# Layer 1's experts in sorted blocks of 128 slots, in fp32, with the output summed by token row

## The chip, the cores and the metric

The kernel runs on one core of one Trainium2 chip. The metric is the device time of one execution in microseconds (us). Each of the core's engines works through its own list of instructions in order and waits on semaphores that the others raise: PE (TensorE: matrix products and transposes), DVE (VectorE), ACT (ScalarE), POOL (GpSimd, which here mainly issues indirect DMAs) and SP, which only issues DMAs.

## The reference, cut to what matters

Two transformer layers over 2048 tokens (4 sequences of 512) of width 256. Each layer normalises its input and adds to it an attention and a mixture of experts. Layer 1 has a gated linear attention (a recurrence along each sequence), and 8 experts of hidden width 176, of which each token uses 2, beside a shared expert of width 352:

```python
x = x + _L0_attn_ref(xn, ...) + _L0_ffn_ref(xn, ...)   # layer 0: 32 experts, 8 a token
xn = _layernorm(x, axis=-1)
# _L1_attn_ref: q = silu(xn Wq') / 4, k = sigmoid(xn Wk'), g = log_sigmoid(-k)
S = jnp.exp(g_t)[:, :, None] * S + k_t[:, :, None] * v_t[:, None, :]
o_t = jnp.einsum('bk,bkv->bv', q_t, S)
go = o @ Wog.T + x @ Wig.T
rms = o * jax.lax.rsqrt(jnp.mean(o * o, axis=-1, keepdims=True) + EPS) * g_weight
return rms * go * jax.nn.sigmoid(go)
# _L1_ffn_ref: two of 8 experts a token, by a softmax over 8 logits
g = jnp.einsum('th,nfh->ntf', h, gate_w)
u = jnp.einsum('th,nfh->ntf', h, up_w)
e = jnp.einsum('ntf,nhf->nth', jax.nn.silu(g) * u, down_w)
routed = jnp.einsum('nth,tn->th', e, wmat)
shared = jax.nn.silu(sg) * su @ sh_down_w.T
```

## The kernel before, in words

The tokens lie in 16 tiles of 128, in two halves of 8 tiles, and all sits in on-chip memory but the sorted rows and the experts' down weights. The program has three stretches.

*Up to some 356 us*: layer norm, layer 0's shared expert, its routing, its linear attention. DVE works out for each of a token's 8 experts a slot in a sorted list, and POOL writes the token rows into that list in DRAM with 128 indirect DMAs (L543, `xg<-tok`, 128 rows each, 64 a half).

*Some 356 to 886 us*: layer 0's routed experts. A half's list is cut into `NB` = 95 blocks of 128 slots, each for one expert, so there are 190 blocks. In a step of the loop over blocks PE does, for a block, two transposes of the loaded rows (`block_turn`, L808), the gate and up product (`block_up`, L824: two matmuls of 352 columns), two transposes of the hidden values (L835) and the down product (`block_down`, L845); ACT does the silu (L1199, one a block) and two copies out of PSUM, DVE the product with the up half (L1628) and a copy (L1621). The program interleaves neighbouring blocks. SP's queue loads each block's rows (`xb`, 4 buffers) and down weights (`wd`, 3 buffers) and stores its output rows into a list `yg` in DRAM. It also loads the gate and up weights in four pieces, two of them at block steps 4 and 10. When all blocks of a half are stored, POOL fetches the outputs back by token with 64 indirect DMAs into a ring of 6 buffers (L554, `yk<-yg`), and DVE adds each, times its routing weight, to the token rows `acc` (L1637, "combine"). For half 0 there is one combine a block step, from step 103; from step 167 on, `prepare(0, ...)` normalises half 0 for layer 1 and routes it.

*From 886 us*: layer 1's experts as 56 units. A unit is one of 14 tiles of 128 hidden features (8 experts of 176 and the shared 352, side by side) for one block of 512 tokens: all experts are computed for all tokens, and a product with a selector (L1040, the first instruction of a unit on PE) spreads each token's routing weights over the features. Products are exact enough through `three` (L872 to L874): weights and values are split into a high and a low part in the fast format fp32r, and three products of 512 columns add up. A unit has 18 of them. The splitting takes ACT casts and DVE and POOL subtractions. Beside the units run the 64 combines of half 1's layer 0 outputs, `COMBINE1` = 5 a unit; then `prepare(1, ...)`; then the recurrence of the attention, in steps at fixed units: two products for q and k (`KQ_AT`), the decays on DVE, 16 chunks, the mean square, and the gated output. The output is kept by feature, and POOL adds it to `acc`.

Of the kernel before, what the change touches and what calls it, by code (L numbers as in the profile page):

```python
# [15 lines left out]
P = 128  # L16
# [26 lines left out]
ALL_BLOCKS = 2 * NB  # L43
# [50 lines left out]
SPLIT1_AT = NB + 72


# [9 lines left out]
def build(nc, x_nat, w_attn, sh_gu, sh_dn, wgu0, wdn0, vecs, rows, consts, w_gla, moe1, expand1, out_t):  # L108
    with ExitStack() as ctx:
# [39 lines left out]
        xn_hi = main("xn_hi", [P, KD, T], F32R)  # L149
        xn_lo = main("xn_lo", [P, KD, T], F32R)  # L150
# [12 lines left out]
        table = small("table", [1, 2, 96], I32)  # L163
        score1 = small("score1", [P, NT, E1])
# [6 lines left out]
        comb = small("comb", [P, NT, KC1])  # L171
        wide1 = small("wide1", [P, 2, HT * G1 * G1])

# [53 lines left out]
        w_raw = late("w_raw", [P, 2, 3 * D])  # L227
        e_raw = late("e_raw", [P, 2, P])
        e_sel = late("e_sel", [P, 2, P], F32R)
        w_gu_hi = late("w_gu_hi", [P, 2, 2 * D], F32R)  # L230
        w_gu_lo = late("w_gu_lo", [P, 2, 2 * D], F32R)
        w_dn_hi = late("w_dn_hi", [P, 2, D], F32R)
        w_dn_lo = late("w_dn_lo", [P, 2, D], F32R)
        gate = late("gate", [P, 2, BLK])
        h_hi = late("h_hi", [P, 2, BLK], F32R)
        h_lo = late("h_lo", [P, 2, BLK], F32R)
        kq_at = W_AT + 32768
        kq = region(kq_at, HI_AT)
        kq_hi = kq("kq_hi", [P, KD, 2, BATCH, P], F32R)
        kq_lo = kq("kq_lo", [P, KD, 2, BATCH, P], F32R)  # L240
        gla = region(kq_at, HI_AT)
        q_bd = gla("q_bd", [P, NCH, BATCH, CH])
        k_bd = gla("k_bd", [P, NCH, BATCH, CH])
        e_bd = gla("e_bd", [P, NCH, BATCH, CH])
        og_hi = gla("og_hi", [P, KD, 2 * D], F32R)
        og_lo = gla("og_lo", [P, KD, 2 * D], F32R)
        rec_q = gla("rec_q", [P, SEQ])
        rec_k = gla("rec_k", [P, SEQ])
        run = gla("run", [P, SEQ])
        x_chunk = gla("x_chunk", [P, 2, KD, BATCH, CH])  # L250
        sc = gla("sc", [P, 2, P])
        ke = gla("ke", [P, 2, P])
        v_nat = gla("v_nat", [P, 2, D])
        s_st = gla("s_st", [P, 2, D])
        a_hi = gla("a_hi", [P, KD, 2, BLK], F32R)
        free_sp = region(SP_AT, WD_AT)
        a_lo = free_sp("a_lo", [P, KD, 2, BLK], F32R)
        std = free_sp("std", [P, 2, BLK])
        w1_raw = region(WD_AT, YK_AT)("w1_raw", [P, KD, 2 * HEAD + 2 * D])
        og_gate = w1_raw[:].rearrange("p k n -> p (k n)")[:, 0:KD * BLK].rearrange("p (k n) -> p k n", k=KD)  # L260
        turned = region(TOK_AT, W_AT)("turned", [P, QUARTERS, 2, D])
        free_tok = region(TOK_AT, W_AT)
        square = free_tok("square", [P, 2, KD, BLK])
        comb_t = free_tok("comb_t", [KC1, T], F32R)


        xg = [nc.dram_tensor(f"xg{h}", (SLOTS, D), F32).ap() for h in range(2)]
        yg = [nc.dram_tensor(f"yg{h}", (SLOTS, D), F32).ap() for h in range(2)]


# [143 lines left out]
        def _(sp):  # L414
# [64 lines left out]
            for g in range(4):  # L479
                block_rows(g)  # L480
# [1499 lines left out]
```

## Time and profile before

| what | value |
|---|---|
| time, median of 3 runs | 1304.95 us (1303.08 to 1321.61) |
| profiled execution, time | 1307.17 us |
| profiled execution, span of the instructions | 1305.4 us |
| PE busy | 82% of the span |
| DVE, ACT, POOL busy | 41%, 29%, 24% |
| granted TensorE clock, mean | 0.903 of full |

The profile is of one execution, whose own time is 1.8 us over its span and 2.2 us over the median. "Busy" counts the time in which an engine has an instruction running; "remote" as the releaser of a wait is the profile's word for another core or a queue that it doesn't know (this kernel has one core), and "issue" for waiting on nothing that it shows.

### The profile page before, as it was taken

What the parts mean: (1) busy time and instruction counts of PE and PEld (TensorE: products, weight loads), DVE (VectorE), ACT (ScalarE), POOL (GpSimd) and SP (SyncE); (2) the same over time, 40 slices, a digit from 0 to 9 for tenths busy, and PEclk for the clock granted to TensorE, in tenths of its full rate; (3) what the DMA queues carried; (4) which work ended last, traced back from release to release, by engine and by line L of the source; (5) the groups of instructions that cost most, each with busy time, mean ns of one, the idle gap of its engine ahead of it and who ended that gap; (6) DMA issues with size and microseconds to landing.
All of it is one profiled execution on the core that took longest, in us unless ns stands there. A gap on an engine that the chain in (4) does not pass through costs nothing.

```text
span 1305.4 us, 17210 instructions
## 1 busy us (share of the span) xinstructions
PE 1072.3 (82%) x4648; PEld 764.4 (59%) x4648; DVE 538.1 (41%) x1355; ACT 384.6 (29%) x963; POOL 316.9 (24%) x327
## 2 busy tenths in 40 slices
PE   5941630678678999999999999997588998999995
PEld 4720410345555666766667676665356776888773
DVE  6520200276312232323244444345478548444443
ACT  2200000111122333333333333542124433444521
POOL 3177577100000000000233331205567110000112
PEclk9875765788788999999999999998779999999999
DMA  9994122000075555555577777354332101001001
GB/s 359 372 374 178 71 103 103 26 1 1 23 257 179 175 177 170 179 171 177 176 223 225 228 228 213 105 160 136 98 97 78 34 30 32 32 26 37 25 17 49
DMA packets 100189, 174.37 MB, mean 134 GB/s; under 512 B 13782, under 2 KB 64946, under 8 KB 99458
## 3 DMA queue, kind: packets, MB, share of 16 engines
q1 hardware_dynamic: 87810, 139.69, 32.6%
q0 software_dynamic: 12288, 33.57, 8.3%
q8 instruction: 44, 0.72, 0.2%
q14 instruction: 47, 0.39, 0.1%
HBM read 104.52 MB, written 68.68 MB: 133 GB/s over the span
## 4 chain that ended last, share of the span: by engine, by line
PE 67%; another core or an unknown queue 11%; issue 10%; DVE 3%; DMA 3%; ACT 2%; SPq 1%; POOL 1%; POOLq 0%; DVEq 0%; ACTq 0%
PE banks L824 17%; PE banks L845 12%; PE banks L872 6%; PE banks L874 5%; PE banks L873 5%; PE banks L808 3%; PE banks L835 3%; DMA xb<-xg 3%; PE banks L745 2%; PE banks L1040 2%; PE banks L798 1%; PE banks L679 1%; PE banks L753 1%; PE banks L646 1%
## 5 line engine op out<-in xcount | busy, mean ns | idle before, releaser
L824 PE MATMUL banks<-wgu,xt 128*128 x760 | 302.0, 480 | 1.4 <-issue 0.8
L554 POOL DMA_INDIRECT yk<-yg,slot_idx x128 | 124.6, 974 | 588.3 <-issue 407.8
L845 PE MATMUL banks<-wd,ht 88*128 88x256 f32 x760 | 199.3, 385 | 6.3 <-DVE ht L1621 3.2
L1621 DVE COPY ht<-banks 88x256 f32<-88x256 f32 x190 | 79.9, 421 | 231.7 <-PE banks L835 208.0
L543 POOL DMA_INDIRECT xg<-tok,slot_idx x128 | 124.9, 976 | 84.7 <-DVE slot_idx L1464 42.1
L845 PEld LDWEIGHTS banks<-wd,ht 88*128 88x128 f32 x760 | 131.6, 193 | 18.5 <-DVE ht L1621 4.4
L824 PEld LDWEIGHTS banks<-wgu,xt 128*128 128x128 f32 x760 | 121.1, 194 | 34.0 <-issue 23.4
L1199 ACT ACTIVATE sg<-banks 128x176 f32<-128x176 f32 x190 | 60.4, 318 | 215.0 <-PE banks L824 179.1
L1628 DVE TENSOR_TENSOR hid<-sg,banks 128x176 f32<-128x176 f32 x190 | 64.2, 338 | 108.8 <-ACT sg L1199 104.6
L704 PE MATMUL banks<-shd,sh_t 128*128 128x256 f32 x96 | 30.8, 469 | 91.3 <-issue 87.8
L872 PE MATMUL banks<-xn_hi,w_gu_hi 128*128 128x512 f32 x224 | 102.7, 458 | 0.0
L1205 ACT COPY yb<-banks 128x256 f32<-128x256 f32 x190 | 70.8, 373 | 99.3 <-PE banks L845 98.3
L808 PEld LDWEIGHTS banks<-cst,xb 128*128 128x128 f32 x380 | 53.9, 144 | 72.0 <-issue 29.9
L874 PE MATMUL banks<-xn_hi,w_gu_lo 128*128 128x512 f32 x224 | 92.6, 413 | 0.0
L873 PE MATMUL banks<-xn_lo,w_gu_hi 128*128 128x512 f32 x224 | 92.1, 411 | 0.0
L808 PE MATMUL banks<-cst,xb 128*128 128x128 f32 x380 | 75.1, 280 | 18.1 <-DMA xb<-xg 17.6
L704 PEld LDWEIGHTS banks<-shd,sh_t 128*128 128x128 f32 x96 | 21.3, 230 | 101.3 <-issue 92.0
L835 PEld LDWEIGHTS banks<-cst,hid 128*88 128x88 f32 x380 | 47.0, 124 | 55.1 <-issue 34.5
L1192 ACT COPY xt<-banks 128x256 f32<-128x256 f32 x190 | 70.8, 373 | 27.4 <-PE banks L808 26.7
L835 PE MATMUL banks<-cst,hid 128*88 128x128 f32 x380 | 73.9, 277 | 0.0
L1848 DVE TENSOR_TENSOR gate<-gate,banks 128x512 f32<-128x512 f32 x56 | 38.4, 685 | 84.0 <-ACT gate L1312 77.3
L1637 DVE SCALAR_TENSOR_TENSOR acc<-yk,wk,acc 128x256 f32<-128x256 f32 x128 | 61.5, 481 | 10.4 <-DMA yk<-yg,slot_idx 5.6
(254 smaller groups left out, 1502.6 us busy)
## 6 DMA issues: line engine op xcount, KB each, us to landing
wd<-in_wdn SPq DMA_DIRECT2D x190, 176.0 KB
xg<-zeros SPq DMA_DIRECT2D x38, 640.0 KB
xb<-xg SPq DMA_DIRECT2D x190, 128.0 KB
yg<-yb SPq DMA_DIRECT2D x190, 128.0 KB
w_raw<-in_moe SPq DMA_DIRECT2D x28, 384.0 KB
wgu<-in_wgu SPq DMA_DIRECT2D x1, 4576.0 KB
wgu<-in_wgu SPq DMA_DIRECT2D x2, 2112.0 KB, 9.8
wgu<-in_wgu SPq DMA_DIRECT2D x1, 2464.0 KB, 11.8
```

The source lines that it names most:

```text
L543: pool.indirect_dma_start(xg[h], bass.IndirectOffsetOnAxis(ap=slot_idx[:, t, k:k + 1], axis=0), tok[:, t, :], None).then_inc(scat_in[s], 16)
L554: pool.indirect_dma_start(yk[:, n % YK_RING, :], None, yg[h], bass.IndirectOffsetOnAxis(ap=slot_idx[:, t, k:k + 1], axis=0))\
L808: mm = pe.transpose(bank[4][:, k * P:(k + 1) * P], xb[:, g % XB_RING, k * P:(k + 1) * P], eye)
L824: mm = pe.matmul(bank[2 + g % 2][:, 0:2 * F0], xt[:, g % 2, k, :], wgu[:, bass.ds(expert[0], 1), k, :].rearrange("p a n -> p (a n)"), star ...
L835: mm = pe.transpose(bank[6][0:FH, c * P:(c + 1) * P], hb_[:, g % 2, c * FH:(c + 1) * FH], eye)
L845: mm = pe.matmul(bank[7][:, 0:D], ht[:, g % 2, c, :], wd[:, g % WD_RING, c, :], start=c == 0, stop=c == 1, skip_group_check=True)
L872: pe.matmul(out, wh[wsl], mh[msl], start=start, stop=False, skip_group_check=True)
L873: pe.matmul(out, wh[wsl], ml[msl], start=False, stop=False, skip_group_check=True)
L874: return pe.matmul(out, wl[wsl], mh[msl], start=False, stop=stop, skip_group_check=True)
L1192: v.copy(xt[:, g % 2].rearrange("p k n -> p (k n)"), bank[4][:, 0:D])\
L1205: v.copy(yb[:, g % YB_RING, :], bank[7][:, 0:D]).then_inc(y_done, 1)
L1621: v.tensor_copy(ht[:, g % 2].rearrange("p c n -> p (c n)"), bank[6][0:FH, 0:D])\
```

## The change

Layer 1's experts become blocks in the same loop as layer 0's. The program makes one list of 268 blocks: the 190 of layer 0 (steps 0 to 189), then for each half of layer 1 16 shared blocks (two a tile of 128 tokens, one for each half of the 352 features; they read the normalised values directly, need no transposes of rows, no store and no fetch) and 23 routed blocks: steps 190 to 228 for half 0, 229 to 267 for half 1. All products are fp32; the fp32r parts, the selector product and the splitting go.

New or moved steps: slots and a block table for layer 1 (`PLACE_AT`, `TABLE_AT`); 16 scatters a half of the normalised rows (`rows_out1`); 16 fetches and combines a half for layer 1 (steps 233 to 248, one a step, and 268 to 275, two a step); half 1's layer 0 combines at steps 193 to 218, two or three a step; the attention's recurrence from step 227 (`RECUR_AT`): q and k at 227 and 228, decays 229 to 234, chunks 235 to 250, mean square 251 to 254, gated output 263 to 278. The last two thirds of that output come after the last block. The output is turned to token rows by PE and added by DVE. SP clears ten more pieces of DRAM near the start, loads the small weights of layer 1 at step 16 (1600 KB) and its gate and up weights at steps 163 and 169 (1408 KB each), and no longer loads `w_raw` tiles.

```diff
+for _h in range(2):
+    BLOCKS += [Block(1, _h, _b, False) for _b in range(2 * HT)] + [Block(1, _h, _b, True) for _b in range(NB1)]
...
+for _n in range(SCATTERS):
+    COMBINE_AT.setdefault(NB + 8 + _n, []).append(_n)
+    COMBINE_AT.setdefault(LAYER0_BLOCKS + 3 + _n * 2 // 5, []).append(SCATTERS + _n)
+for _n in range(SCATTERS1):
+    COMBINE_AT.setdefault(LAYER0_BLOCKS + SHARED1 + NB1 + 4 + _n, []).append(2 * SCATTERS + _n)
+    COMBINE_AT.setdefault(ALL_BLOCKS + _n // 2, []).append(2 * SCATTERS + SCATTERS1 + _n)
+PREP_AT = (NB + 8 + SCATTERS, LAYER0_BLOCKS + 3 + (SCATTERS - 1) * 2 // 5 + 1)
+RECUR_AT = PREP_AT[1] + LOGITS_AT + 2
...
+                if g == 16:
+                    sp.dma_start(shw1[:], sh_gu1).then_inc(shared1_in, 16)
+                    sp.dma_start(shd1[:], sh_dn1).then_inc(shared1_in, 16)
+                    sp.dma_start(w1_raw[:], w_gla).then_inc(gla_in, 16)
+                if g in (NB + 68, NB + 74):
+
+                    e = E1 // 2 * (NB + 68, NB + 74).index(g)
                     sp.wait_ge(gu_mm, NB + 64)
-                    load_tile(0, 0)
-                    load_tile(1, 1)
...
+                    sp.dma_start(wgu_1[:, e:e + E1 // 2], wgu1[:, e:e + E1 // 2]).then_inc(wgu1_in, 16)
...
+            def rows_out1(h):
+                pool.wait_ge(slots1_done, h + 1)
+                pool.wait_ge(fill1_in, 16 * 2 * -(-NB1 // FILL_ROWS))
+                for t in range(HT * h, HT * h + HT):
+                    for k in range(TOPK1):
+                        pool.indirect_dma_start(xg1[h], bass.IndirectOffsetOnAxis(ap=slot_idx1[:, t, k:k + 1], axis=0),
+                                                tok[:, t, :], None).then_inc(scat1_in[h], 16)
+
+            outputs_in(0, 0)
+            rows_out1(0)
+            outputs_in(0, 1)
...
+            rows_out1(1)
+            outputs_in(1, 0)
+            outputs_in(1, 1)
...
-                        mm = three(side[:], KQ, (everything, k, w, b, everything),
-                                   XN, (everything, k, blk(b)), b == 0 and k == 0, b == 3 and k == 1)
+                        mm = pe.matmul(bank[w][:], kq[:, k, w, b, :], xn[:, k, blk(b)],
+                                       start=b == 0 and k == 0, stop=b == 3 and k == 1, skip_group_check=True)
...
+            for g in range(END_AT):
+                nxt = BLOCKS[g + 1] if g + 1 < ALL_BLOCKS else None
+                if nxt:
+                    block_up(nxt, 0)
+                if g < ALL_BLOCKS:
+                    block_hidden_turn(BLOCKS[g])
+                if nxt:
+                    block_up(nxt, 1)
+                if g + 2 < ALL_BLOCKS and BLOCKS[g + 2].routed:
+                    block_turn(BLOCKS[g + 2])
+                steps(g, 0)
+                if g < ALL_BLOCKS:
+                    block_down(BLOCKS[g])
+                steps(g, 1)
...
+            def block_shared(k):
+                dve.wait_ge(d_mm, k.g + 1)
+                v.tensor_tensor(acc[:, k.tile, :], bank[7][:, 0:D], acc[:, k.tile, :], ALU.add).then_inc(sh1_added, 1)
...
+            def output_add(c, a):
+                dve.wait_ge(y1_tp, 2 * c + a + 1)
+                for j in range(2):
+                    t = 4 * c + 2 * a + j
+                    last = v.scalar_tensor_tensor(out=acc[:, t, :], in0=bank[5][:, j * D:(j + 1) * D],
+                                                  scalar=rms[:, t:t + 1], in1=acc[:, t, :],
+                                                  op0=ALU.mult, op1=ALU.add)
+                last.then_inc(y_turned, 1)
...
+            for g in range(END_AT):
+                if g < ALL_BLOCKS:
+                    block_hidden_turned(BLOCKS[g])
                 if g + 1 < ALL_BLOCKS:
-                    block_hidden(g + 1)
...
+                    block_hidden(BLOCKS[g + 1])
+                steps(g, 0)
+                for n in COMBINE_AT.get(g, ()):
+                    combine(n)
+                if g < ALL_BLOCKS and not BLOCKS[g].routed and BLOCKS[g].part == 1:
+                    block_shared(BLOCKS[g])
+                steps(g, 1)
```

The order of DVE around half 1's combines. Before, inside the units: `gate` and `h_lo` are the unit's own work, `acc<-yk` a combine, and BN_STATS takes the statistics of a finished tile.

```order
L1637 SCALAR_TENSOR_TENSOR acc<-yk,wk,acc 128x256 [waits combined,yk_in0]
L1637 SCALAR_TENSOR_TENSOR acc<-yk,wk,acc 128x256 [waits combined,yk_in1]
L1637 SCALAR_TENSOR_TENSOR acc<-yk,wk,acc 128x256 [waits combined,yk_in2]
L1637 SCALAR_TENSOR_TENSOR acc<-yk,wk,acc 128x256 [waits combined,yk_in3]
L1361 BN_STATS bn<-acc 128x6 [waits combined]
L1364 BN_AGGR mean_var<-bn 128x2 [waits chain]
L1637 SCALAR_TENSOR_TENSOR acc<-yk,wk,acc 128x256 [waits yk_in4]
L1848 TENSOR_TENSOR gate<-gate,banks 128x512 [waits cw_mm,silu_done]
L1852 TENSOR_TENSOR gate<-gate,banks 128x512 [waits weighted,up_mm]
L1728 TENSOR_TENSOR w_dn_lo<-w_raw,w_dn_hi 128x256 [waits down_mm,dn_hi_done]
L1863 TENSOR_TENSOR h_lo<-gate,h_hi 128x512 [waits down_mm,h_hi_done]
```

After, among the shared blocks of half 0: `ht` and `hid` are the block's copy and product, and `acc<-banks` adds a finished pair of shared blocks.

```order
L1495 COPY ht<-banks 88x256 [waits d_mm,ht_tp]
L1501 TENSOR_TENSOR hid<-sg,banks 128x176 [waits ht_tp,sg_done]
L1515 SCALAR_TENSOR_TENSOR acc<-yk,wk,acc 128x256 [waits combined,yk_in5]
L1515 SCALAR_TENSOR_TENSOR acc<-yk,wk,acc 128x256 [waits combined,yk_in0]
L1495 COPY ht<-banks 88x256 [waits d_mm,ht_tp]
L1501 TENSOR_TENSOR hid<-sg,banks 128x176 [waits ht_tp,sg_done]
L1515 SCALAR_TENSOR_TENSOR acc<-yk,wk,acc 128x256 [waits combined,yk_in1]
L1235 BN_STATS bn<-acc 128x6 [waits combined]
L1238 BN_AGGR mean_var<-bn 128x2 [waits chain]
L1515 SCALAR_TENSOR_TENSOR acc<-yk,wk,acc 128x256 [waits combined,yk_in2]
L1515 SCALAR_TENSOR_TENSOR acc<-yk,wk,acc 128x256 [waits combined,yk_in3]
L1506 TENSOR_TENSOR acc<-banks,acc 128x256 [waits d_mm]
```

Five combines stood between two groups of a unit's DVE work; now two or three stand between the copy and product of one block and those of the next.

The order of POOL after half 1's layer 0 outputs are fetched. Before (`kq_hi`, `e_bd`, `og_hi` are operands of the attention):

```order
L565 TENSOR_TENSOR xn_lo<-xn,xn_hi 128x2x256 [waits norm_hi]
L554 DMA yk<-yg,slot_idx 128x256 [waits y_st2,combined,y_st1,y_st0]
L554 DMA yk<-yg,slot_idx 128x256 [waits combined] x63
L574 MEMSET kq_hi 128x2048 [waits gu_mm]
L575 MEMSET kq_lo 128x2048
L576 MEMSET e_bd 128x2048
L578 CAST og_hi<-w_raw 128x1024 [waits gla_in]
```

After (L588 are the scatters of half 1's rows, the two L579 pairs the fetches of layer 1's outputs of half 0 and of half 1):

```order
L600 MEMSET s_st 128x256
L601 MEMSET kq 128x2048
L605 COPY kq<-w_raw 128x4x16 [waits pool_chain]
L605 COPY kq<-w_raw 128x4x16 x3
L588 DMA xg<-tok,slot_idx_84 2944x256 [waits fill1_in,slots1_done]
L588 DMA xg<-tok,slot_idx_84 2944x256 x15
L579 DMA yk<-yg,slot_idx_84 128x256 [waits y_st2,combined,y_st1,y_st0]
L579 DMA yk<-yg,slot_idx_84 128x256 [waits combined] x15
L579 DMA yk<-yg,slot_idx_84 128x256 [waits y_st2,combined,y_st1,y_st0]
L579 DMA yk<-yg,slot_idx_84 128x256 [waits combined] x15
```

The fetches of half 0's layer 1 outputs, which the combines of steps 233 to 248 wait for, stand behind the 16 scatters of half 1. Those wait for `slots1_done`, which DVE raises at step 232, just ahead of the first of these combines (steps 232 and 233 on DVE, after):

```order
L1593 MAX top_slot_83<-slot_77 128x8 x7
L1595 TENSOR_SCALAR slot_idx_84<-top_slot_83 128x16 [waits chain]
L1642 SCALAR_TENSOR_TENSOR rec_q<-rec_q,run 128x512
L1644 TENSOR_TENSOR rec_k<-rec_k,std 128x512
L1647 TENSOR_TENSOR std<-rec_k,run 128x512 [waits chain]
L1495 COPY ht<-banks 88x256 [waits d_mm,ht_tp]
L1501 TENSOR_TENSOR hid<-sg,banks 128x176 [waits ht_tp,sg_done]
L1515 SCALAR_TENSOR_TENSOR acc<-yk,wk_86,acc 128x256 [waits combined,yk_in2]
L1598 TENSOR_SCALAR is_end_81<-ends_79,cst 128x8
```

Before, the slots of layer 1 did not exist, and DVE had no combine at that place.

The end of PE's list, after (L970 and L973 are a gate product for 512 tokens, in two parts, L986 the turning of the output, L851 the last block's down product):

```order
L837 MATMUL banks<-cst,hid 88x128
L970 MATMUL banks<-xn,w_raw 128x512 [waits go_silu,o_done]
L970 MATMUL banks<-xn,w_raw 128x512
L973 MATMUL banks<-o_t,w_raw 128x512 x2
L851 MATMUL banks<-wd,ht 128x256 [waits y_done,sh1_added,wd_in1,ht_done]
L851 MATMUL banks<-wd,ht 128x256
L970 MATMUL banks<-xn,w_raw 128x512 [waits go_silu,o_done]
L970 MATMUL banks<-xn,w_raw 128x512
L973 MATMUL banks<-o_t,w_raw 128x512 x2
L986 MATMUL banks<-cst,square 128x128 [waits y_turned,y1_done]
L986 MATMUL banks<-cst,square 128x128 x3
L986 MATMUL banks<-cst,square 128x128 [waits y_turned,y1_done]
```

Behind the last down product stand five of the eight gate products and six of the eight turns, with no block work between them.

## Rows read from the trace of the kernel before

**Rows 1.** The page's first line.

```profile
span 1305.4 us, 17210 instructions
```

**Rows 2.** Single lines: engine, operation, count, duration ns min/median/max, first and last start.

```profile
L1199 ACT ACTIVATE sg<-banks x55: 317/318/319, 481.3 to 618.9; 128x176 f32<-128x176 f32 x55
...
L1040 PE MATMUL banks<-comb_t,e_sel x15: 489/489/489, 1116.0 to 1208.8; 17*128 17x512 f32 x15
...
L845 PE MATMUL banks<-wd,ht x12: 378/379/483, 881.5 to 886.5; 88*128 88x256 f32 x12
...
L554 POOL DMA_INDIRECT yk<-yg,slot_idx x64: 943/949/1420, 889.2 to 989.4; - x64
...
L1637 DVE SCALAR_TENSOR_TENSOR acc<-yk,wk,acc x64: 451/484/500, 893.4 to 992.8; 128x256 f32<-128x256 f32 x64
...
L554 POOL DMA_INDIRECT yk<-yg,slot_idx x6: 945/949/974, 626.4 to 632.7; - x6
...
L543 POOL DMA_INDIRECT xg<-tok,slot_idx x64: 970/974/988, 153.8 to 234.4; - x64
```

**Rows 3.** Timeline of PE, first instruction of two units: start us, us, instruction.

```profile
1062.61 0.50 PE L1040 MATMUL banks<-comb_t,e_sel 17*128 17x512 f32 x1
1067.35 0.50 PE L1040 MATMUL banks<-comb_t,e_sel 17*128 17x512 f32 x1
```

**Rows 4.** Busy time by stretch: us, each engine's busy us, granted clock, DMA.

```profile
75.00:142.00 67.00, 19.14 (x46) 11.61 (x44) 4.39 (x22) 1.89 (x4) 49.57 (x51) 0.61 0.63 233
...
886.60:993.20 106.60, 75.57 (x256) 54.65 (x255) 65.95 (x130) 23.72 (x49) 66.79 (x66) 0.81 0.38 112
```

**Rows 5.** Waits from 163 to 245, 886 to 1000, 620 to 645 us: total, times, longest.

```profile
ACT sh_t L1131 <- remote: 48.4, 3, 41.5
...
ACT gate L1312 <- remote: 30.3, 3, 12.1
...
DVE ht L1621 <- remote: 4.6, 1, 4.6
```

**Rows 6.** Timeline of POOL and ACT around 919 us: [idle before, releaser].

```profile
915.31 0.95 POOL L554 DMA_INDIRECT yk<-yg,slot_idx  x1 [0.30 <-issue]
923.47 0.94 POOL L554 DMA_INDIRECT yk<-yg,slot_idx  x1 [7.21 <-DVE acc L1637]
...
919.32 0.60 ACT L1312 ACTIVATE gate<-banks 128x512 f32<-128x512 f32 x1 [12.12 <-remote]
```

**Rows 7.** Timeline of ACT, the silu of single blocks.

```profile
381.01 0.32 ACT L1199 ACTIVATE sg<-banks 128x176 f32<-128x176 f32 x1 [1.15 <-PE banks L824]
392.83 0.32 ACT L1199 ACTIVATE sg<-banks 128x176 f32<-128x176 f32 x1 [2.40 <-PE banks L824]
395.67 0.32 ACT L1199 ACTIVATE sg<-banks 128x176 f32<-128x176 f32 x1 [1.03 <-PE banks L824]
...
810.01 0.32 ACT L1199 ACTIVATE sg<-banks 128x176 f32<-128x176 f32 x1 [1.03 <-PE banks L824]
815.66 0.32 ACT L1199 ACTIVATE sg<-banks 128x176 f32<-128x176 f32 x1 [2.16 <-PE banks L824]
...
850.04 0.32 ACT L1199 ACTIVATE sg<-banks 128x176 f32<-128x176 f32 x1
```

**Rows 8.** DMA issues of the page: count, KB each, us to landing.

```profile
w_raw<-in_moe SPq DMA_DIRECT2D x28, 384.0 KB
...
wgu<-in_wgu SPq DMA_DIRECT2D x1, 2464.0 KB, 11.8
```

**Rows 9.** Timeline of PE: in a block, and two fp32r products of a unit.

```profile
561.68 0.76 PE L824 MATMUL banks<-wgu,xt 128*128 x2
562.27 0.38 PE L808 MATMUL banks<-cst,xb 128*128 128x128 f32 x2
...
1150.34 0.40 PE L872 MATMUL banks<-xn_hi,w_gu_hi 128*128 128x512 f32 x1
1150.58 0.39 PE L873 MATMUL banks<-xn_lo,w_gu_hi 128*128 128x512 f32 x1
```

More of the change, by code:

```diff
@@ L260, in build @@
[L260 to L264, printed above, removed]
+        wgu_1 = late("wgu_1", [P, E1, KD, 2 * F0])
+        kq = late("kq", [P, KD, 2, BATCH, P])
+        q_bd = late("q_bd", [P, NCH, BATCH, CH])
+        k_bd = late("k_bd", [P, NCH, BATCH, CH])
@@ new lines, in steps @@
+            def steps(g, end):
+                for h in range(2):
+                    prepare(h, g - PREP_AT[h], end)
+                recur(g - RECUR_AT, end)
+            block_turn(BLOCKS[0])
+            block_turn(BLOCKS[1])
+            block_up(BLOCKS[0], 0)
+            block_up(BLOCKS[0], 1)
+            for g in range(END_AT):
[6 more added lines that the diff above has]
+                    block_up(nxt, 1)
+                if g + 2 < ALL_BLOCKS and BLOCKS[g + 2].routed:
+                    block_turn(BLOCKS[g + 2])
[3 more added lines that the diff above has]
+                steps(g, 1)
@@ new lines, in steps @@
+            def steps(g, end):
+                for h in range(2):
+                    prepare(h, g - PREP_AT[h], end)
+                recur(g - RECUR_AT, end)
+            block_turned(BLOCKS[0])
+            block_turned(BLOCKS[1])
+            block_silu(BLOCKS[0])
+            for g in range(END_AT):
+                if g + 1 < ALL_BLOCKS:
+                    block_silu(BLOCKS[g + 1])
+                if g + 2 < ALL_BLOCKS and BLOCKS[g + 2].routed:
+                    block_turned(BLOCKS[g + 2])
+                steps(g, 0)
+                if g < ALL_BLOCKS and BLOCKS[g].routed:
+                    block_result(BLOCKS[g])
+                steps(g, 1)
@@ L1639, in combine0 @@
-                last.then_inc(combined, 1)
-                if k == TOPK0 - 1:
+                v.scalar_tensor_tensor(out=acc[:, t, :], in0=yk[:, n % YK_RING, :],
+                                       scalar=(wk, wk1)[layer][:, t, k:k + 1], in1=acc[:, t, :],
+                                       op0=ALU.mult, op1=ALU.add).then_inc(combined, 1)
+                if layer == 0 and k == TOPK0 - 1:
                     dve.wait_ge(combined, n + 1)
@@ L1701, in prepare @@
+            def prepare(h, n, end):
+                if end == 0:
+                    return
                 if STD_AT <= n < STD_AT + 2:
@@ L1881, in _, with steps @@
-            sums(1)
-            for n in range(UNITS1, LAST_STEP + PREP1_AT):
-                beside_unit(n, 0)
-                beside_unit(n, 1)
+                    link(v.reciprocal(rms[:], rms[:]))
+                if OUT_AT <= n < LAST_STEP:
+                    c, part = divmod(n - OUT_AT, 4)
+                    if part < 2:
+                        output(c, part)
+                    else:
+                        output_add(c, part - 2)
+            def steps(g, end):
+                for h in range(2):
+                    prepare(h, g - PREP_AT[h], end)
+                recur(g - RECUR_AT, end)
```

1074 lines of the change are left out of this document (421 added, 653 removed).

## The prediction, made before the changed kernel had run

> **What bounds the kernel now.** I read the span first [rows 1], then single lines for the pace of each stretch, then the waits where the pace is broken. In the stretch of blocks the silu starts 55 times between 481.3 and 618.9 us [rows 2]: 54 steps of 2.55 us, PE's own work. In the stretch of units PE is the bound too: a unit with nothing beside it takes 1067.35 - 1062.61 = 4.74 us [rows 3], one with a chunk of the recurrence (1208.8 - 1116.0) / 14 = 6.63 us [rows 2], so a chunk costs 1.9 us. The pace breaks between 886.6 us, where the last block ends, and 993.2 us, where the last of half 1's 64 combines ends [rows 2, 4]: PE works 75.6 of 106.6 us, at a mean granted clock of 0.81.
>
> What breaks it is POOL. One gather after another takes (632.7 - 626.4) / 5 = 1.26 us [rows 2], 64 take 80 us, and the first combine comes 6.8 us after the last block. That alone makes 87 us. The other 20 us are three waits of ACT for a signal, 30.3 us together [rows 5], and rows 6 show how one ends: POOL runs out of free buffers at 916.3 us, ACT's signal comes 3 us later, and only then can DVE free a buffer. Such waits, up to 41.5 us long [rows 5], fill the two early stretches in which POOL issues 64 scatters without a pause; in the first PE has 19 us of work in 67 [rows 4]; six gathers in a row inside the block stream held DVE's copy for 4.6 us [rows 5]. So while POOL issues indirect DMAs back to back, the hand-over from PE to DVE and ACT comes late, until POOL pauses. Gathers that are paced one a block step do no harm.
>
> **The change, in order of time.** The raw saving is PE's: 56 units at 4.74 are 265 us, the 78 new blocks take 46 x 2.55 for the routed ones and, without the two row transposes (0.11 us each, by the fp32 pass below), 32 x 2.3 for the shared: 191 us. Of these 74 us I look for what is given back. I follow the span.
>
> *To the end of block 189, 886.6 us before.* SP's queue gets three large loads among the blocks and loses the two `w_raw` tiles. A load of 2464 KB [rows 8] cost its block and the next (395.67 - 381.01) - 2 x 2.55 = 9.6 us; the two tiles of 384 KB [rows 8] cost one step 815.66 - 810.01 - 2.55 = 3.1 us [rows 7]. On the line between these, 1408 KB cost 5.5 and 1600 KB 6.3 us: 5.5 + 5.5 + 6.3 - 3.1 = +14 (if each costs as little as the small one +6, if nearly as much as the large one +20). The ten clears near the start end long before SP's next wait is met, at 356 us: nothing.
> Then the 16 scatters of half 0's rows come at step 180, with no ring to pause them: 16 x 1.28 (L543 [rows 2]: 80.6 / 63) = 20.5 us back to back among running blocks. Six gathers, 7.3 us long, held DVE for 4.6, so 0.63 of the time: +13 (between 0, if the blocks get through, and 20). The preparation of half 0 itself loses the transposes of `acc` (16 of 0.11) and the splits on ACT, DVE and POOL, and gains the small products and DVE operations that find the slots: 0. End of block 189: 886.6 + 14 + 13 = 914.
>
> *Half 1's combines, to step 218.* PE's floor for 29 steps is 69 us, the gathers' floor is 87 as above. The stalls are the question. Before, a unit passed PE's results on twice for five combines and was caught three times, at (106.6 - 87) / 3 = 6.5 us each. A block passes them on twice as well (to ACT for the silu, to DVE for the copy), and there are two blocks to five combines. If the number of catches goes with the hand-overs there are six, 126 us; if it goes with the time POOL is busy, three, 107. I take the middle, 116, with ends of 87 (none) and 145 (nine). The end: 1030.
> Here the Trainium skill has a rule that speaks against this part. A gather in rows 2 takes 949 ns in the median beside the units and the same beside blocks, whose DVE copy out of PSUM runs every step. By the Trainium skill (SBUF — State Buffer, "Who interferes with whom") DVE's copies in their two-port mode lock GpSimd out for the whole instruction, and GpSimd then can't write the descriptors of its DMAs. By it each of some 26 copies could hold a gather back for as long as it lasts, by a DVE instruction of that size (L1637) 0.48 us, so 12 us more in this part; by the gathers' rows it is nothing, and I add nothing.
>
> *Steps 219 to 232.* Ten routed blocks and four shared are 35 us. The preparation of half 1 costs what that of half 0 did: nine steps from 810.01 to 850.04 are 40.0 us [rows 7], less nine plain ones 17.1, less the tiles' 3.1 and the transposes' 1.7: 12.3, now beside blocks instead of units. Slots and table: some 25 small dependent instructions on DVE, 3 us estimated. The products for q and k are now fp32: a pass of 352 columns takes (562.27 - 561.68) / 2 = 0.295 us [rows 9], so one of 512 takes 0.43, and 16 products of two passes take 13.8 us, where three fp32r products at 0.23 us [rows 9] took 11. Decays 2.5. Together 66.5; the end: 1096.
>
> *Step 233.* The first combine of layer 1 is in DVE's list one step behind the slots, but its gather is behind the 16 scatters on POOL. DVE does everything in order, so block 234's copy waits too, and PE with it. The wait: 20.5 us for the scatters and 4.2 from first gather to first combine (889.2 to 893.4 [rows 2]), less a step: +22.4. Nothing on the trace hides it, and nothing can shorten it but a faster scatter. The end of the stall: 1119.
>
> *Steps 233 to 267.* 12 shared and 23 routed blocks, 86 us; 16 chunks at 1.9, 30.4, and 4 more because a chunk's chain over ACT and DVE (some 4 us) no longer hides under a long unit; mean square 64 passes of 128 columns, 6.9; square root with its table load and reciprocal 4; the first three gate products 3 x 8 passes, 10.3; turns and decays 4. Together 146; the end of the last block: 1265.
>
> *The tail.* With no block to cover them stand five gate products (17.2 us), each pair followed by silu, product, turn, add, turn, add, which wait for each other: about 11.4 us for each of the last two blocks of 512 tokens. The last 16 gathers start 2.7 us after the last block as at 889.2 and take 20; two combines stand ahead of each step's add on DVE, so the second block of 512 is done some 14 us in. 14 + 2 x 11.4 + 2.5 for the last store: 39 (33 to 45). Before, units covered nearly all of this. The end: 1304.
>
> So the span goes from 1305.4 to about 1304, and the run, whose median is within 2.2 us of the profiled one, to **1303 us**: 74 us of PE time are saved, 27 given back by loads and scatters among layer 0's blocks, 9 in the combines, 22 at step 233, and the rest by longer fp32 products of the attention and an uncovered tail.
>
> **The rivals.** *Faster:* POOL's bursts don't catch the blocks. For it speaks that the bursts which starved PE most [rows 4, 5] lie in a stretch of other work, and that at 886 us POOL's own pace explains four fifths of the time. Then the combines take 87 and the scatters at step 180 cost 3: 29 + 10 less, about 1264. *Slower:* each hand-over is caught. The place is steps 193 to 218, the price 3 us after POOL's pause [rows 6] on top of 2.5 gathers, and it decides if it happens in more than every other block: nine catches make 145, with the burst at 180 at its full 20: 36 more, about 1339. Against it: in the trace one catch in four units. *No stall at 233:* it would need the gathers ahead of the scatters, which POOL's list excludes; the span would be 1282.
>
> **How the numbers follow.** Within 2% (1279 to 1331), which is about what a measurement of this kernel can tell from no change, lies the forecast with its own errors: 0.55. Faster, 0.26, if the first rival holds or the loads and the tail are both at their low ends as well. Slower, 0.19. The range from 1258 to 1342 leaves out the cases in which a rival comes with all the other terms at the same end.
>
> **What would show it.** Right: block steps of 2.55 us among routed blocks of layer 1; DVE waiting more than 20 us for `yk` at the first layer 1 combine, with scatters on POOL meanwhile; waits for signals from PE around the scatters at step 180; 105 to 127 us from the last layer 0 block to the last of half 1's combines; some 39 us behind the last block. Wrong: a steady step through the scatters, combines at 1.26 us each without a gap, or silu starts 5 us apart in the chunks. I would be most wrong if the hand-overs inside blocks behave differently under POOL's bursts than those of units.

## The result, and the profile after

| | before | after |
|---|---|---|
| time, median of 10 runs | 1312.31 us (1303.08 to 1322.47) | 1401.07 us (1386.70 to 1419.25) |
| profiled execution: time, span | 1307.17, 1305.4 us | 1406.80, 1404.7 us |
| ratio after / before | | 1.063 (95% interval 1.058 to 1.069) |

The changed kernel is 6% slower; 1303 us (1258 to 1342) was forecast. The ratios and their intervals leave out executions that ran in a slower state of the chip; the medians and ranges are of all of them.

The page of after, first line, PE's busy time, the chain that ended last, and PE's weight loads for the gate and up products (busy us, mean ns | idle before them):

```profile
span 1404.7 us, 17400 instructions
...
PE 1055.1 (75%) x4400; PEld 691.2 (49%) x4400; DVE 471.7 (34%) x1379; ACT 332.0 (24%) x921; POOL 328.1 (23%) x346
...
PE 65%; issue 13%; another core or an unknown queue 11%; DVE 6%; DMA 4%; ACT 1%; POOL 0%; SPq 0%; DVEq 0%; ACTq 0%; POOLq 0%
...
L827 PEld LDWEIGHTS banks<-wgu,xt 128*128 128x128 f32 x944 | 148.6, 196 | 181.2 <-issue 179.5
```

PE is busy for 17 us less than before, in a span that is 99 us longer (1305.4 to 1404.7). So PE got no more work; it stands idle more, and the last row says ahead of what: 179.5 us ahead of the gate and up products, with nothing that the profile could name as the releaser.

The silu of the block stream, single line, first and last start (compare the first row of [rows 2]):

```profile
L1131 ACT ACTIVATE sg<-banks x44: 317/317/318, 481.5 to 618.8; 128x176 f32<-128x176 f32 x44
```

43 steps in 137.3 us: 3.19 us a block, where it was 2.55. These are blocks of layer 0, whose products, data and schedule the change leaves as they were. The timeline of one step, PE, ACT and DVE (compare [rows 9]):

```profile
544.87 0.46 PE L827 MATMUL banks<-wgu,xt 128*128 x1
545.16 0.38 PE L794 MATMUL banks<-cst,xb 128*128 128x128 f32 x2
545.38 1.03 PE L851 MATMUL banks<-wd,ht 88*128 88x256 f32 x4
545.58 0.37 ACT L1125 COPY xt<-banks 128x256 f32<-128x256 f32 x1
545.71 0.34 DVE L1501 TENSOR_TENSOR hid<-sg,banks 128x176 f32<-128x176 f32 x1 [0.52 <-ACT sg L1131]
546.84 0.85 PE L827 MATMUL banks<-wgu,xt 128*128 x2 [0.43 <-issue]
```

The next block's rows (`xt`) and hidden values (`hid`) are ready at 545.95 and 546.05, the last matmul of the down product ends at 546.41, and the gate and up product starts at 546.84. What PE does in between stands on its sequencer (the rows of `PEldq`); the register read of after, single line:

```profile
L807 PEldq TENSOR_LOAD <-table x44: 296/298/324, 482.3 to 619.6; - x44
L807 PEldq FUSED_REGOPS  x44: 151/151/151, 482.6 to 619.9; - x44
```

This is the read of the block's expert number from `table` into a register, 0.30 us, and register arithmetic of 0.15 us, once a block. The kernel before has it too. The order of PE's list, shortened, shows the difference, before and then after:

```
L817 TENSOR_LOAD table
L817 ISA x2
L824 ISA [waits hid_done,xt_done]
L824 MATMUL banks<-wgu,xt 128x352

L807 TENSOR_LOAD table [waits xt_done,hid_done]
L807 ISA x2
L827 ISA
L827 MATMUL banks<-wgu,xt 128x352
```

Before, the read is ahead of the two waits and runs while PE still works on the block before. After, `block_up` waits first and reads then, so the read stands between the waits and the matmul in every routed block. In a step of the kernel before, the gate and up product starts before the down product has ended, at 546.01:

```profile
544.98 1.03 PE L845 MATMUL banks<-wd,ht 88*128 88x256 f32 x4
545.85 0.76 PE L824 MATMUL banks<-wgu,xt 128*128 x2
```

It starts 0.16 us ahead of that end before and 0.43 us behind it after: 0.59 us a step, of which the read and its arithmetic are 0.45. The moved read is a rearrangement of `block_up` that came with the change:

```diff
                if c == 0:
+                    if k.g >= 2:
+                        pe.wait_ge(hid_done, k.g - 1)
+                    if k.routed:
+                        pe.wait_ge(xt_done, k.n + 1)
...
-                    expert[0] = pe.value_load(table[0:1, h, b:b + 1], min_val=0, max_val=E0 - 1)
-                    pe.wait_ge(xt_done, g + 1)
-                    if g >= 2:
-                        pe.wait_ge(hid_done, g - 1)
...
+                        expert[0] = pe.value_load(table[0:1, k.half, k.b:k.b + 1], min_val=0, max_val=E0 - 1)
```

What the prediction looked for is there as well. The first combine of layer 1 on DVE at step 233, and POOL meanwhile (first and last scatter of half 1, first fetch):

```profile
1211.10 0.48 DVE L1515 SCALAR_TENSOR_TENSOR acc<-yk,wk,acc 128x256 f32<-128x256 f32 x1 [21.08 <-DMA yk<-yg,slot_idx]
...
1187.80 1.23 POOL L588 DMA_INDIRECT xg<-tok,slot_idx  x1 [67.49 <-DVE slot_idx L1595]
...
1207.05 0.96 POOL L588 DMA_INDIRECT xg<-tok,slot_idx  x1 [0.30 <-issue]
1208.31 0.98 POOL L579 DMA_INDIRECT yk<-yg,slot_idx  x1 [0.30 <-issue]
```

DVE waits 21.1 us, behind 16 scatters at 1.28 us. And the waits of 968 to 990 us, where half 0's 16 scatters run among blocks (total, times, longest; compare [rows 5]):

```profile
DVE ht L1495 <- remote: 14.9, 1, 14.9
...
ACT sg L1131 <- remote: 6.7, 1, 6.7
```

### The profile page after: what moved, and what is told of

Read it like the earlier page. It is cut to its first block, busy times and chain, and to the rows that moved or that the text cites. A ratio compares the mean times of both kernels' runs of the same rounds, so it can differ in the third digit from the quotient of the medians.

```text
span 1404.7 us, 17400 instructions
## 1 busy us (share of the span) xinstructions
PE 1055.1 (75%) x4400; PEld 691.2 (49%) x4400; DVE 471.7 (34%) x1379; ACT 332.0 (24%) x921; POOL 328.1 (23%) x346
## 4 chain that ended last, share of the span: by engine, by line
PE 65%; issue 13%; another core or an unknown queue 11%; DVE 6%; DMA 4%; ACT 1%; POOL 0%; SPq 0%; DVEq 0%; ACTq 0%; POOLq 0%
PE banks L827 24%; PE banks L851 16%; PE banks L837 4%; PE banks L794 4%; DMA xb<-xg 3%; PE banks L731 2%; PE banks L784 1%; PE banks L690 1%; PE banks L739 1%; PE banks L920 1%; PE banks L970 1%; PE banks L665 1%; PE banks L673 1%; PE banks L973 1%
## 5 line engine op out<-in xcount | busy, mean ns | idle before, releaser
L827 PE MATMUL banks<-wgu,xt 128*128 x944 | 390.8, 497 | 94.4 <-issue 92.2
L579 POOL DMA_INDIRECT yk<-yg,slot_idx x160 | 153.9, 962 | 807.6 <-issue 477.3
L851 PE MATMUL banks<-wd,ht 88*128 88x256 f32 x944 | 251.3, 389 | 14.5 <-DVE ht L1495 14.4
L1495 DVE COPY ht<-banks 88x256 f32<-88x256 f32 x268 | 112.7, 421 | 443.8 <-PE banks L837 324.8
L827 PEld LDWEIGHTS banks<-wgu,xt 128*128 128x128 f32 x944 | 148.6, 196 | 181.2 <-issue 179.5
L851 PEld LDWEIGHTS banks<-wd,ht 88*128 88x128 f32 x944 | 164.7, 194 | 34.4 <-DVE ht L1495 17.8
L565 POOL DMA_INDIRECT xg<-tok,slot_idx x128 | 123.0, 961 | 79.7 <-issue 37.0
L837 PE MATMUL banks<-cst,hid 128*88 128x128 f32 x536 | 106.4, 282 | 0.0
L794 PE MATMUL banks<-cst,xb 128*128 128x128 f32 x472 | 92.5, 279 | 14.5 <-DMA xb<-xg 13.9
L1515 DVE SCALAR_TENSOR_TENSOR acc<-yk,wk,acc 128x256 f32<-128x256 f32 x160 | 76.8, 480 | 33.6 <-DMA yk<-yg,slot_idx 29.2
L588 POOL DMA_INDIRECT xg<-tok,slot_idx x32 | 31.1, 972 | 151.2 <-DVE slot_idx L1595 142.1
L851 PE MATMUL banks<-shd,ht 88*128 88x256 f32 x128 | 40.9, 448 | 25.6 <-DVE ht L1495 17.4
L827 PE MATMUL banks<-shw,xn 128*128 128x352 f32 x128 | 54.2, 508 | 0.0
## 6 DMA issues: line engine op xcount, KB each, us to landing
wgu<-in_wgu SPq DMA_DIRECT2D x2, 2112.0 KB, 10.3
```

Source lines behind the costliest of these rows:

```text
L565: pool.indirect_dma_start(xg[h], bass.IndirectOffsetOnAxis(ap=slot_idx[:, t, k:k + 1], axis=0), tok[:, t, :], None).then_inc(scat_in[s], 16)
L579: pool.indirect_dma_start(yk[:, n % YK_RING, :], None, y, bass.IndirectOffsetOnAxis(ap=idx[:, t, k:k + 1], axis=0))\
L794: mm = pe.transpose(bank[4][:, c * P:(c + 1) * P], xb[:, k.n % XB_RING, c * P:(c + 1) * P], eye)
L827: mm = pe.matmul(bank[2 + k.g % 2][:, 0:2 * F0], rows_, weights, start=c == 0, stop=c == 1, skip_group_check=True)
L837: mm = pe.transpose(bank[6][0:FH, c * P:(c + 1) * P], hb_[:, k.g % 2, c * FH:(c + 1) * FH], eye)
L851: mm = pe.matmul(bank[7][:, 0:D], ht[:, k.g % 2, c, :], weights, start=start and c == 0, stop=c == 1 and (k.routed or k.part == 1), skip_g ...
```

## The experiments

The runs of one group were made on one chip, beside the kernel before, whose median there was 1314.99 (e1 to e3), 1309.61 (e4 to e7) and 1308.42 us (the last four). So the times of e1 and of e4 to e7 come from two chips, and differences of a few us between them say little.

**e1_early_load.** The changed kernel with the read ahead of the waits:

```diff
             def block_up(k, c):
+                if c == 0 and k.routed:
+                    if k.layer == 1 and k.b == 0:
+                        pe.wait_ge(table1_done, k.half + 1)
+                    expert[0] = pe.value_load((table, table1)[k.layer][0:1, k.half, k.b:k.b + 1], min_val=0,
+                                              max_val=(E0, E1)[k.layer] - 1)
                 if c == 0:
                     if k.g >= 2:
                         pe.wait_ge(hid_done, k.g - 1)
```

> The changed kernel with one edit: PE reads a block's expert number into its register ahead of the waits for the block's rows and hidden values, as the kernel before does, not behind them. Theory A: the read (0.30 us of loading and 0.17 of register work, on PE's sequencer) behind the waits is what stretched every routed block's step from 2.49 to 3.18 us. Then layer 0's steps go back to 2.49 to 2.55, 190 x 0.66 = 125 us, and the 46 routed blocks of layer 1 lose some 20 to 30 more where nothing else holds them: 1245 to 1285 us, below the kernel before. Rival B: the step is longer for another reason (where the tiles lie on chip, the list of blocks, more transfers): 1385 to 1410 us and steps of 3.18.

1290.85 us (1280.44 to 1300.38), ratio to before 0.980 (0.972 to 0.989): 110 us less than the changed kernel, by this edit alone. The silu, single line, and the weight loads for the gate and up products, whose wait of 179.5 us is now 61.0:

```profile
L1133 ACT ACTIVATE sg<-banks x55: 317/318/319, 480.2 to 619.5; 128x176 f32<-128x176 f32 x55
...
L829 PEld LDWEIGHTS banks<-wgu,xt 128*128 128x128 f32 x944 | 150.3, 197 | 64.0 <-issue 61.0
```

54 steps in 139.3 us, 2.58 us a block. Rival B falls. The time is 6 us above the expected range's end. In the traces layer 0's blocks give back 87.6 us (643.6 less 556.0), not 125, and the rest of the blocks 9.1, not 20 to 30. Plain steps are 0.61 us shorter, which would make 115 in layer 0; under loads, scatters and preparation less comes of it, since shorter steps have less slack: under the load of 2464 KB blocks 8 to 9 took 12.5 us here and 8.1 in the changed kernel. The rest of 0.03 us a block against before stays unexplained.

**e2_before_late_load.** The opposite edit in the kernel before:

```diff
-                    expert[0] = pe.value_load(table[0:1, h, b:b + 1], min_val=0, max_val=E0 - 1)
                     pe.wait_ge(xt_done, g + 1)
                     if g >= 2:
                         pe.wait_ge(hid_done, g - 1)
+                    expert[0] = pe.value_load(table[0:1, h, b:b + 1], min_val=0, max_val=E0 - 1)
```

> The kernel before with the opposite edit: PE's register read moved behind the two waits. Theory A: layer 0's block step goes from 2.49 to about 3.18 us, 190 steps give +115 to +130: 1420 to 1445 us. Rival B: no change, 1300 to 1320 us, and steps of 2.49.

1389.81 us (1386.35 to 1397.97), ratio 1.061 (1.054 to 1.067). The silu:

```profile
L1199 ACT ACTIVATE sg<-banks x45: 317/318/319, 482.2 to 619.2; 128x176 f32<-128x176 f32 x45
```

44 steps in 137.0 us, 3.11 us a block: the mechanism holds in the kernel before too. The size was put too high, +75 for +115 to +130. From the first silu to that of block 189 it is +80 (603.2 for 523.5): 0.56 us a step would give 106, and the loads and the preparation, which a slow step covers better, take 26 back. Blocks 8 to 9 took 11.8 us under the load of 2464 KB before [rows 7], 8.7 here.

**The prediction's own terms.** With e1 as a base they can be read. The table gives the time between the silu starts of blocks, in us (from each kernel's timeline of ACT; the last rows from the start of the span, and to its end). Blocks 24 to 96 are plain ones; the weights of layer 1 are loaded from 16 (in e7 and e9 from 24) and from 163 on; half 0's scatters run at 183 to 187, half 1's combines at 193 to 218, the first layer 1 combine stands at 233.

| blocks | before | after | e1 | e4 | e5 | e6 | e7 | e9 |
|---|---|---|---|---|---|---|---|---|
| 0 to 189 | 523.5 | 643.6 | 556.0 | 540.0 | 541.9 | 551.2 | 514.0 | 525.4 |
| 24 to 96 | 184.2 | 230.0 | 186.1 | 187.5 | 186.5 | 185.9 | 188.7 | 187.6 |
| 183 to 187 | | 28.2 | 26.7 | 27.1 | 10.3 | 26.6 | 10.2 | 27.1 |
| 189 to 219 | | 114.9 | 113.2 | 114.5 | 111.9 | 112.4 | 113.1 | 112.2 |
| 235 to 238 | | 39.3 | 37.6 | 39.1 | 35.7 | 14.7 | 15.4 | 14.5 |
| 238 to 245 | | 29.2 | 29.2 | 29.2 | 29.2 | 35.2 | 35.3 | 36.9 |
| first silu | 360.5 | 358.7 | 350.7 | 353.5 | 349.8 | 342.0 | 360.3 | 321.8 |
| after the last silu | | 52.9 | 51.0 | 50.4 | 49.9 | 51.0 | 51.3 | 52.9 |

**e3_combine_later.** e1, with `NB1 + 12` for `NB1 + 4` in `COMBINE_AT`: the first layer 1 combine at step 241.

> The first experiment's kernel, and the 16 combines of layer 1's half 0 start at step 241 instead of 233, when the 16 scatters on POOL should be over. Theory A: DVE's wait of 21.1 us for the first gather is a plain wait in its list, so it goes: 17 to 22 us less than the first experiment. Rival C: while POOL scatters without a pause, the hand-over from PE to DVE and ACT is late anyway and the blocks stand still with or without that combine: 0 to 8 us less, with waits for signals of 10 us and more at steps 233 to 240.

1284.91 us (1274.86 to 1312.02), ratio 0.972 (0.965 to 0.979), 6 us less than e1, which is within the spread of both; blocks 235 to 238 take 29.3 us for 37.6. DVE's wait of 21.1 us is gone and only 8 us are won. The waits of 1098 to 1130 us show what stands in its place:

```profile
DVE sc L1672 <- remote: 7.1, 1, 7.1
...
DVE s_st L1680 <- remote: 5.5, 1, 5.5
ACT o_t L1169 <- remote: 5.4, 1, 5.4
```

Rival C holds: under 16 scatters without a pause PE's results reach ACT and DVE late, combine or not. The waits are shorter than it said, 5 to 7 us and not 10 and more.

**e4_spread_loads.** e1, with the three loads in pieces (those at 163 alike, one expert a step):

```diff
-                if g == 16:
-                    sp.dma_start(shw1[:], sh_gu1).then_inc(shared1_in, 16)
-                    sp.dma_start(shd1[:], sh_dn1).then_inc(shared1_in, 16)
-                    sp.dma_start(w1_raw[:], w_gla).then_inc(gla_in, 16)
+                if 16 <= g < 20:
+                    a, c = divmod(g - 16, 2)
+                    sp.dma_start(shw1[:, a, c], sh_gu1[:, a, c]).then_inc(shared1_in, 16)
```

> The first experiment's kernel (early register read), with SP's three large loads of layer 1's weights cut into 14 pieces of 176 to 352 KB, one or two a step, at steps 16 to 21 and 163 to 170. Theory A: a large load stands ahead of the rows of the next blocks on SP's queue and the blocks wait for it; small pieces fit into the queue's slack. In the first experiment the three cost 8.1, 5.4 and 3.5 us, so 12 to 17 us less than the first experiment. Rival: the bytes cost the same whenever they are moved, since the queue has no slack: 0 to 3 us less, and steps of 3 us and more through the pieces.

1273.27 us (1263.02 to 1287.33), ratio 0.968 (0.961 to 0.976). Blocks 0 to 189 take 16.0 us less than in e1, as expected. The silu at the first load, e1 and then e4:

```profile
420.16 0.32 ACT L1133 ACTIVATE sg<-banks 128x176 f32<-128x176 f32 x1 [1.08 <-PE banks L829]
430.19 0.32 ACT L1133 ACTIVATE sg<-banks 128x176 f32<-128x176 f32 x1 [2.40 <-PE banks L829]
```

```profile
421.65 0.32 ACT L1135 ACTIVATE sg<-banks 128x176 f32<-128x176 f32 x1 [1.08 <-PE banks L831]
424.19 0.32 ACT L1135 ACTIVATE sg<-banks 128x176 f32<-128x176 f32 x1 [1.08 <-PE banks L831]
```

A step of 10.0 us in e1; in e4 the pieces pass at 2.54 us a step.

**e5_pace_scatters_0.** e1, with half 0's combines three in two steps, so that its scatters come earlier, and one scatter a step:

```diff
-    COMBINE_AT.setdefault(NB + 8 + _n, []).append(_n)
+    COMBINE_AT.setdefault(NB + 8 + _n * 2 // 3, []).append(_n)
...
+            paced = ([PREP_AT[0] + 16 + i for i in range(SCATTERS1)], None)
...
+                        if paced[h]:
+                            pool.wait_ge(gu_mm, paced[h][TOPK1 * (t - HT * h) + k])
```

> The first experiment's kernel, in which half 0's layer 0 combines come three in two steps (103 to 145), its preparation and routing 21 steps earlier, and POOL's 16 scatters of its rows one a block step (each waits for that step's gate and up product) where they came without a pause. Theory C: only indirect DMAs back to back make the hand-over from PE late, so the 16.6 us lost at steps 183 to 185 go: 12 to 18 us less than the first experiment. Rival: each scatter costs its own part wherever it stands: 0 to 5 us less, and steps of 3.5 us through the scatters.

Blocks 183 to 187 take 10.3 us for 26.7, and 0 to 189 take 14.1 less. The whole time doesn't show it: 1283.26 us (1278.08 to 1291.57), ratio 0.981 (0.974 to 0.987), as e1's.

**e6_pace_scatters_1.** e1, with half 1's scatters two a step and the combine at 245 (`paced = (None, [PREP_AT[1] + 16 + i // 2 ...])`, `NB1 + 16`).

> The first experiment's kernel, in which the 16 scatters of half 1's rows come two a step (from the product of block 235 on) and the 16 combines of layer 1's half 0 start at step 245. Theory C: what held PE at step 235 is the late hand-over under scatters without a pause, which moving the combine alone did not end; with both gone the 25 us lost at steps 235 to 237 shrink to at most 7: 18 to 25 us less than the first experiment. Rival: the chunk steps are too short for two scatters, or the rows of block 245 come late: 5 to 10 us less, as with the combine moved alone.

1268.05 us (1247.72 to 1284.24), for which there is no interval. Blocks 235 to 238 take 14.7 us for 37.6, and 6.0 of the 22.9 won are lost again at 238 to 245: 17 net, a little under what theory C expected. POOL's timeline shows the pauses, each ended by PE's product:

```profile
1078.46 0.96 POOL L592 DMA_INDIRECT xg<-tok,slot_idx  x1 [4.65 <-PE banks L833]
1079.73 0.96 POOL L592 DMA_INDIRECT xg<-tok,slot_idx  x1 [0.30 <-issue]
1083.41 1.06 POOL L592 DMA_INDIRECT xg<-tok,slot_idx  x1 [2.71 <-PE banks L833]
```

**e7_all** and **e7_again.** e4, e5 and e6 together, and layer 0's last two loads of gate and up weights one expert a step; the small loads of layer 1 move to step 24 for it.

> All of it: early register read, spread loads, both halves' scatters paced, the combine moved, and also the two late loads of layer 0's gate and up weights (steps 4 and 10) in pieces of one expert a step. If the parts add up: 15 + 15 + 20 us and 18 for the two loads less than the first experiment, about 1223 us (1210 to 1240). If what is saved in one place is lost in the next (a later wait takes over): 1250 to 1270.

> The kernel with all parts once more, as the base for the three that follow on the same chip: within 1% of its first time, 1235 to 1260 us.

1247.24 us (1238.07 to 1250.37), ratio 0.949 (0.942 to 0.956), and again 1247.37 (1221.84 to 1254.39), 0.942 (0.932 to 0.952): 5 to 6% faster than before. Between the first and the last silu the parts add up: 834.1 us for e1's 896.6, 62.5 less. The parts had been expected to make 68. The profiled spans differ by 52.7 only, since the first silu came at 360.3 us in this execution and at 350.7 in e1's; the medians differ by 44, and e1's profiled execution is the longest of its four.

**e8_output_order.** e7 with the gated output in the order gates 0, gates 1, turns 0, gates 2, turns 1, gates 3, turns 2, turns 3.

> The kernel with all parts, with the gated output in another order: the gate products of a block of 512 tokens stand ahead of the turns of the block before it, so that PE has products to do while ACT and DVE work on the last ones. Theory D: the tail (48 us and more behind the last block, where 39 were forecast) is PE waiting in a chain of silu, product, turn and add, so it shrinks towards what is PE's own work there, some 33 us: 8 to 15 us less than the base. Rival: the last 16 gathers and the adds behind them on DVE set the end: 0 to 4 us less.

1243.99 us (1237.49 to 1259.77), ratio 0.953 (0.947 to 0.960), 3 us below its base and within its spread. From the last silu to the end it takes 44.4 us for 51.3, but blocks 264 to 267 take 3.0 more: some 4 us won, theory D's size is missed.

**e9_burst_back.** e7 with half 0 as in e1.

> The kernel with all parts, but half 0's scatters without a pause and its combines one a step again, as in the changed kernel. In the traces the pause cost 14 us up to the end of layer 0's blocks, while the whole times of two runs on different chips did not show it. Theory C: 10 to 18 us more than the base, with a step of 15 us and more at 184. Rival: the lost time is won back later: 0 to 5 us more.

1247.09 us (1223.02 to 1267.93), ratio 0.951 (0.943 to 0.958): the same as its base. Yet its silu shows the burst, a step of 14.9 us:

```profile
820.27 0.32 ACT L1140 ACTIVATE sg<-banks 128x176 f32<-128x176 f32 x1 [3.49 <-remote]
835.18 0.32 ACT L1140 ACTIVATE sg<-banks 128x176 f32<-128x176 f32 x1 [7.40 <-remote]
```

Blocks 0 to 189 take 11.4 to 13.3 us more than in e7 and e7_again (514.0 and 512.1). So the loss is there in the trace, while the whole times of 1223 to 1268 us are too wide apart to tell. Where their spread comes from, the traces show: the first silu comes at 321.8 us in this execution and at 360.3 in e7's, with the same program up to there. The waits ahead of it, 50 to 320 us in e9 and 50 to 350 in e7:

```profile
ACT sh_s L1067 <- remote: 32.2, 3, 17.3
```

```profile
ACT sh_s L1067 <- remote: 95.2, 4, 36.6
...
DVE sh_h L1392 <- remote: 67.2, 6, 30.6
```

It is the same kind of wait, under layer 0's 128 scatters. How much of it falls on an execution varies with the program unchanged; what decides it, no run shows.

**e10_short_lead.** e7, with `lead = 3` for the ring's 6 in POOL's wait while half 1's layer 0 outputs are fetched.

> The kernel with all parts, in which POOL may be 3 gathers ahead of DVE instead of 6 while half 1's layer 0 outputs are combined (steps 193 to 218). Theory C: a late hand-over ends when POOL pauses, so shorter runs of gathers end it earlier: the stretch of 103 us shrinks to 88 to 97 us, the whole by 5 to 15 us. Rival: the stretch is bound by the gathers, and with a lead of 3 the 4.2 us from a gather to its combine come out from under cover: the stretch grows by 0 to 15 us.

1245.27 us (1229.75 to 1256.59), ratio 0.948 (0.940 to 0.955). Blocks 193 to 219 take 99.2 us for 103.2 and 105.6 in the bases, and 219 to 226 lose 2.4 to 2.7 of it. Neither expectation is met; what sets this stretch stays open.

## Why the prediction was wrong

**The step that failed** is in "The change, in order of time": "The raw saving is PE's", which takes 2.55 us for every routed block, and the part to the end of block 189, which lists loads, scatters and preparation and takes layer 0's 190 blocks as they were. The edit of `block_up` was costed at nothing without a look at PE's order there, though the list of PE shows the moved waits in two rows. Its price is 110 us by the medians (e1 against after) and 97 between the first and the last silu of the two traces, more than all that the forecast gave back to loads, scatters, combines and step 233 (58). The read itself is 0.30 us on the trace; behind the waits it stretches a step by 0.56 to 0.61 us (3.19 for 2.58 here, 3.11 for 2.55 in e2). Ahead of the waits, as before and in e1, PE's other work hides it. The Trainium skill (DMA: Bandwidth & Descriptors, "Latency and other measured facts") gives a floor of about 600 ns for a `tensor_load`. The trace differs: the instruction takes 0.30 us, half of that, and only the whole stretch of a step comes near the figure.

**The other terms held, in size.** With the read where it was, the forecast's sum of 1304 us of span stands beside 1298.3 in e1. Some of that nearness is luck: the first silu came 9.7 us earlier in e1's execution than in that of the kernel before (350.7 for 360.4), and misses of either sign partly cancel. One by one:

- *To block 189*: +27 forecast, 32.5 measured (556.0 for 523.5). Loads 14 forecast; 16.0 go with them in e4, which are the new ones without the 3.1 that the old tiles gave back, so 13 net. The scatters: 13 forecast, 16.4 measured (26.7 less 10.3). The plain steps of 2.58 us, not 2.55, are not in the forecast.
- *Combines*: 116 forecast from the end of block 189 to the last combine. In e1 the down product of block 189 starts at 909.1 and the last combine at 1020.5: 111. The size is near, its working was not: ACT's silu and DVE's copy were each caught six times in e1, where I took three to six in all, but for some 4 us each and not 6.5.

```profile
ACT sg L1133 <- remote: 24.3, 6, 5.3
...
DVE ht L1497 <- remote: 20.2, 6, 4.9
```

- *The 12 us that were left out* by the rule of the Trainium skill on DVE's two-port copies (SBUF — State Buffer, "Who interferes with whom"): rightly, for gathers among blocks took 946 ns in the median, 949 beside units [rows 2]. This is no test of the rule. The section holds it for copies whose operands meet the conditions of that mode, and the prediction did not ask whether this copy, out of PSUM, does.

```profile
L579 POOL DMA_INDIRECT yk<-yg,slot_idx x64: 942/946/1141, 1008.1 to 1111.2; - x64
```

- *Steps 219 to 232*: 66.5 forecast; from the silu of 219 to that of 233 e1 takes 64.0.
- *Step 233*: 22.4 forecast, a wait of 21.1 measured. "Nothing on the trace hides it" gives one cause where there were two: the combine's wait and the burst of scatters lie over each other. Taking the first away gave 8 us (e3), pausing the second as well 17 net (e6).
- *Steps 233 to 267*: with the stall 168 forecast, 163.4 in e1.
- *The tail*: 39 (33 to 45) forecast behind the last block. In e1 its down product ends at 1253.1 and the span at 1298.3: 45. Two things add to it that the forecast had not counted. The first gate product (L972) after PE's waits for the turns took 3.25 and 3.35 us, not 1.88, at a granted clock of 0.55 and 0.54, the lower of its two levels (1.2 and 2.4 GHz): 2.8 us. And ACT's silu started 4.0 us after its gate product (L975) had ended, again just behind POOL's last gather. Reordering won 4 us of the tail (e8).

```profile
1252.05 1.03 PE L853 MATMUL banks<-wd,ht 88*128 88x256 f32 x4
...
1264.82 3.25 PE L972 MATMUL banks<-xn,w_raw 128*128 128x512 f32 x4
1269.63 1.88 PE L972 MATMUL banks<-xn,w_raw 128*128 128x512 f32 x4
1271.35 1.88 PE L975 MATMUL banks<-o_t,w_raw 128*128 128x512 f32 x4
...
1274.85 0.94 POOL L579 DMA_INDIRECT yk<-yg,slot_idx  x1 [0.30 <-issue]
1277.20 0.60 ACT L1203 ACTIVATE og_gate<-banks 128x512 f32<-128x512 f32 x1 [6.77 <-remote]
```

**Right in mechanism**: the change does save PE's time (busy 1072.3 us before, 1022.0 in e1), and e1, which is the change without the moved read, is 1 to 3% faster than before (0.972 to 0.989). The rival "faster" fell: the bursts do catch the blocks. The rival "slower" named another place (steps 193 to 218) and, with 1339 us, another size.

**Open**: why PE's results reach ACT and DVE late under indirect DMAs without a pause (the runs show that pauses end it, not what holds it), what bounds steps 193 to 218, and how much of the 11 to 16 us that half 0's burst costs shows in whole times.

## What to carry to other kernels

Read the order of the bound engine's list in the steady loop first: a register read moved from ahead of a wait to behind it shows there as two rows. Here it cost 0.56 to 0.61 us in a step that hid nothing of it and some 100 us in all, which outweighed what the change saved. When an edit rewrites a function of the steady loop, price the loop before pricing what is new. Scatters and large loads among tight steps were best handed out one or two a step here: 16.4 us at the burst of half 0's scatters, 17 net at that of half 1's (with its combines moved as well) and 16.0 for three loads came back that way in the stretches, and the whole kernel came to 0.94 to 0.95 of the one before.

## What was not expected of the hardware

The same program took 322 to 360 us to its first block from one execution to the next, by waits for hand-overs from PE under 128 scatters (95.2 us of them on one ACT line in one execution, 32.2 in another). The same stretch in e6 ended between them, at 342.0 us. This spread, not the change under study, sets how small a difference a run of this kernel can show.
